# Reordering the slots of a pipelined attention stage: input transposes first, the maximum turned in another PSUM bank, rows loaded nine slots ahead

### What does this kernel compute?

```python
x = x + tanh(g_xattn[0]) * xattn(layernorm(x), ctx, ctx, mask, ...)   # here
x = x + tanh(g_ffn[0]) * moe_ffn(layernorm(x), Wr, W1, W2)             # its layernorm and x @ Wr: here
...
def xattn(Q, K, V, mask, ...):
    q, k, v = heads(Q @ Wq.T + bq), heads(K @ Wk.T + bk), heads(V @ Wv.T + bv)
    scores = einsum('bhqd,bhkd->bhqk', q, k) / sqrt(16)
    scores = where(mask == 0, -1e9, scores)
    attn = softmax(scores, axis=-1)
    return merge(einsum('bhqk,bhkd->bhqd', attn, v)) @ Wo.T + bo
```

### What does the change do?

The rows of x are loaded nine slots ahead on four semaphores of their own, apart from the context, which stays at eight; the rows no longer wait for a transpose. TensorE turns the maximum of batch s early in slot s, in the bank `pvbank` in place of `fbank`, transposes the inputs ahead of the value projection, and waits for the maximum's copy before it weighs. ScalarE copies the inputs' high parts ahead of the values. VectorE's two chains of statistics are interleaved. The maximum's parts are still made by VectorE.

```diff
--- before.py
+++ after.py
@@ -155,18 +155,18 @@
     return mm
 
 
-AHEAD_LOAD, AHEAD_STATS, AHEAD_TURN, AHEAD_V = 8, 7, 6, 2
+AHEAD_ROW, AHEAD_LOAD, AHEAD_STATS, AHEAD_TURN, AHEAD_V = 9, 8, 7, 6, 2
 
 
 def slots(eng, n):
 
 
-    for s in range(-AHEAD_LOAD, 4):
+    for s in range(-AHEAD_ROW, 4):
         yield s, s % 4, s // 4
-    with eng.Fori(1, n // 4 - 2) as j:
+    with eng.Fori(1, n // 4 - 3) as j:
         for r in range(4):
             yield 4 * j + r, r, j
-    for s in range(n - 8, n + 2):
+    for s in range(n - 12, n + 2):
         yield s, s % 4, s // 4
 
 
@@ -185,6 +185,7 @@
         self.pair = 2 * j + k // 2
         self.buf = (k // 2) % 2
         self.quad = j + k // 4
+        self.turn = k % 4
 
 
 def cross_attention(nc, ctx, K):
@@ -357,7 +358,8 @@
     mv1, mv2, ve1, ve2 = sb("mv1", [P, 2]), sb("mv2", [P, 2]), sb("ve1", [P, 1]), sb("ve2", [P, 1])
     rs1, sh1, rs2, sh2 = sb("rs1", [P, 1]), sb("sh1", [P, 1]), sb("rs2", [P, 1]), sb("sh2", [P, 1])
 
-    ld = [sem("ld0"), sem("ld1")]
+    rowl = [sem(f"row{i}") for i in range(4)]
+    ctxl = [sem("ctx0"), sem("ctx1")]
     stl = [sem("stack0"), sem("stack1")]
     negd = [sem("neg0"), sem("neg1")]
     zeroed = sem("zeroed")
@@ -438,12 +440,14 @@
                     sp.dma_start(qst[base:base + 2, at.buf, :, at.half * P:(at.half + 1) * P],
                                   nm[tt * H:(tt + 1) * H, :]).then_inc(negd[at.half], 16)
 
+            def load_row(at):
+                sp.dma_start(row(at.b), K.x[bass.ds(at.b, 1)].rearrange("a p d -> p (a d)")).then_inc(rowl[at.turn], 16)
             def load(at):
                 if not first(at.b, 2):
                     sp.wait_ge(tin, at.b - 1)
-                sp.dma_start(row(at.b), K.x[bass.ds(at.b, 1)].rearrange("a p d -> p (a d)")).then_inc(ld[at.half], 16)
                 sp.dma_start(cin[:, at.half, :], K.ctx[bass.ds(at.b, 1)].rearrange("a p d -> p (a d)")
-                             ).then_inc(ld[at.half], 16)
+                             ).then_inc(ctxl[at.half], 16)
                 zr = E * K.cap // n
                 sp.dma_start(K.parts[bass.ds(at.b * zr, zr), :].rearrange("r d -> (r d)").rearrange("(p k) -> p k", p=P),
                              zeros[:, :]).then_inc(zeroed, 16)
@@ -455,6 +459,8 @@
                 if r % 2 == 0 and inside(s + 2, n):
                     read_masks(Batch(r, j, 2))
                     read_stacks(s, Batch(r, j, 2))
+                if inside(s + AHEAD_ROW, n):
+                    load_row(Batch(r, j, AHEAD_ROW))
                 if inside(s + AHEAD_LOAD, n):
                     load(Batch(r, j, AHEAD_LOAD))
                 if inside(s + 1, n):
@@ -544,9 +550,9 @@
 
             def turn_inputs(s, at):
                 pe.wait_ge(xhs, at.b + 1)
-                pe.wait_ge(ld[at.half], 32 * (at.pair + 1))
-                if not first(s, 0):
-                    pe.wait_ge(nms, s + 1)
+                pe.wait_ge(ctxl[at.half], 16 * (at.pair + 1))
+                if not first(s, 3):
+                    pe.wait_ge(lgs, s - 2)
                 elif not first(at.b, 1):
                     pe.wait_ge(xlo, at.b)
                 for c in range(DC):
@@ -556,9 +562,11 @@
                                       K.ident[:, :])
                 mm.then_inc(tin, 1)
 
-            def weigh(at, u, buf):
+            def weigh(s, at, u, buf):
                 pe.wait_ge(exps, 2 * at.b + u + 1)
                 if u == 0:
+                    if inside(s, n):
+                        pe.wait_ge(nms, s + 1)
                     pe.wait_ge(vzs, at.b + 1)
                     if not first(at.b, 1):
                         pe.wait_ge(cos, at.b)
@@ -577,8 +585,6 @@
                 pe.wait_ge(ts, b + 1)
                 if inside(s + AHEAD_TURN, n):
                     pe.wait_ge(xlo, s + AHEAD_TURN + 1)
-                elif inside(s, n):
-                    pe.wait_ge(nms, s + 1)
                 else:
                     pe.wait_ge(lgs, b)
                 for c in range(DC):
@@ -616,28 +622,30 @@
                     mm = pe.matmul(obank[:, 0:D], coT[:, c * P:(c + 1) * P], wo[:, c, :], start=False, stop=c == DC - 1)
                 mm.then_inc(ymm, 1)
 
-            def turn_max(s, b):
+            def turn_max(b):
                 pe.wait_ge(nlo, b + 1)
-                if inside(s - 2, n):
-                    pe.wait_ge(lgs, s - 1)
-                else:
-                    pe.wait_ge(xlo, s + AHEAD_TURN + 1)
-                pe.matmul(fbank[0:2 * H, 0:P], parts[:, :, :, :].rearrange("p t l b -> p (t l b)"), identb[:, :],
+                if not first(b, 2):
+                    pe.wait_ge(cos, b - 1)
+                elif not first(b, 1):
+                    pe.wait_ge(nms, b)
+                pe.matmul(pvbank[0:2 * H, 0:P], parts[:, :, :, :].rearrange("p t l b -> p (t l b)"), identb[:, :],
                           start=True, stop=True).then_inc(ngm, 1)
 
             for s, r, j in slots(pe, n):
                 which, at = projection(s, r, j)
                 if inside(s - 1, n):
                     scores_turned(Batch(r, j, -1), 1)
+                if inside(s, n):
+                    turn_max(s)
+                if inside(s + AHEAD_TURN, n):
+                    turn_inputs(s, Batch(r, j, AHEAD_TURN))
                 if inside(s + AHEAD_V, n):
                     project_v(s, r, Batch(r, j, AHEAD_V))
-                if inside(s + AHEAD_TURN, n):
-                    turn_inputs(s, Batch(r, j, AHEAD_TURN))
                 if inside(s + 1, n):
                     scores(Batch(r, j, 1), 0)
                 if inside(s - 1, n):
-                    weigh(Batch(r, j, -1), 0, (r - 1) % 4)
-                    weigh(Batch(r, j, -1), 1, (r - 1) % 4)
+                    weigh(s, Batch(r, j, -1), 0, (r - 1) % 4)
+                    weigh(s, Batch(r, j, -1), 1, (r - 1) % 4)
                 if inside(s + 1, n):
                     scores(Batch(r, j, 1), 1)
                 if inside(s - 2, n):
@@ -650,8 +658,6 @@
                     route(s - 2)
                 if inside(s - 1, n):
                     out_project(s, s - 1)
-                if inside(s + 1, n):
-                    turn_max(s, s + 1)
 
         @block.scalar
         def _(act):
@@ -659,7 +665,7 @@
                 act.wait_ge(ngm, at.b + 1)
                 if not first(at.b, 1):
                     act.wait_ge(negd[1 - at.half], 16 * NEGS * (at.pair if at.half == 0 else at.pair + 1))
-                act.activation(nm[:, :], fbank[0:2 * H, 0:P], ACT.Copy).then_inc(nms, 1)
+                act.activation(nm[:, :], pvbank[0:2 * H, 0:P], ACT.Copy).then_inc(nms, 1)
 
             def exponents(b, u):
                 act.wait_ge(stmm, 2 * b + u + 1)
@@ -679,6 +685,8 @@
 
             def inputs_high(at):
                 act.wait_ge(tin, at.b + 1)
+                if not first(at.b, 4):
+                    act.wait_ge(vmm, at.b - 3)
                 act.activation(xT[:, at.buf, :, 0, :, at.half * P:(at.half + 1) * P],
                                fbank[:, :].rearrange("p (s c k) -> p s c k", s=2, c=DC), ACT.Copy).then_inc(xhi, 1)
 
@@ -722,10 +730,10 @@
                     max_out(Batch(r, j, 0))
                 if inside(s - 1, n):
                     exponents(s - 1, 1)
+                if inside(s + AHEAD_TURN, n):
+                    inputs_high(Batch(r, j, AHEAD_TURN))
                 if inside(s + AHEAD_V, n):
                     v_out(Batch(r, j, AHEAD_V), (r + AHEAD_V) % 4)
-                if inside(s + AHEAD_TURN, n):
-                    inputs_high(Batch(r, j, AHEAD_TURN))
                 if inside(s - 2, n):
                     normalise_out(s - 2)
                     t_out(s - 2)
@@ -743,17 +751,25 @@
             def residual(b):
                 dve.wait_ge(ymm, b + 1)
                 dve.scalar_tensor_tensor(row(b), obank[:, 0:D], g, row(b), ALU.mult, ALU.add).then_inc(xress, 1)
+            def stats_out(b):
                 dve.wait_ge(xress, b + 1)
+                if not first(b, 1):
+                    dve.wait_ge(mv2s, b)
+                dve.sem_inc(K.passed, 1)
+                dve.bn_stats(st2[:, :], row(b)).then_inc(bn2, 1)
+            def moments_out(b):
+                dve.wait_ge(bn2, b + 1)
                 if not first(b, 1):
                     dve.wait_ge(ln2s, 2 * b)
                 dve.sem_inc(K.passed, 1)
-                dve.bn_stats(st2[:, :], row(b)).then_inc(bn2, 1)
-                dve.wait_ge(bn2, b + 1)
-                dve.sem_inc(K.passed, 1)
                 dve.bn_aggr(mv2[:, :], st2[:, :]).then_inc(mv2s, 1)
 
             def unit_max(b, u):
                 dve.wait_ge(smm, 2 * b + u + 1)
+                if u == 0 and not first(b, 1):
+                    dve.wait_ge(nlo, b)
                 half = NB // 2
                 dve.tensor_reduce(negm[:, :, u * half:(u + 1) * half],
                                   sbank[:, :].rearrange("p (t i k) -> p t i k", t=2, i=half), AX.X, ALU.max, negate=True
```

(21 more changed lines are left out.)

### Where does the old version spend its time?

How to read it: one execution, slowest core, us unless ns; L and a number is a source line. 1 busy time by engine, 2 the same in 40 slices (tenths; PEclk the granted TensorE clock), 3 DMA queues, 4 the chain that set the end, 5 groups by cost and what they waited for, 6 DMA issues and landing times. The chain is left out here.

```text
span 3503.1 us, 92581 instructions
## 1 busy us (share of the span) xinstructions
PE 3002.4 (86%) x28905; PEld 2103.8 (60%) x29070; DVE 2298.8 (66%) x5092; ACT 1757.8 (50%) x3413; POOL 1077.3 (31%) x1990
## 2 busy tenths in 40 slices
PE   3999999999999811399999999988997997999998
PEld 2766767667777611166666666655664894555554
DVE  3888888889888788322222222226775337999997
ACT  1666666666666535322222222214553337888886
POOL 2222222222222147500111011007774902333333
PEclk8999999999999956699999999989998999999999
DMA  3455554455554323412222222113332552323332
GB/s 98 131 140 136 140 135 130 132 140 139 137 140 136 81 67 117 117 49 73 73 73 65 55 75 52 50 39 101 106 106 80 140 148 73 90 85 90 90 88 62
DMA packets 429002, 348.60 MB, mean 100 GB/s; under 512 B 197459, under 2 KB 404310, under 8 KB 428886
## 3 DMA queue, kind: packets, MB, share of 16 engines
q1 hardware_dynamic: 356342, 244.19, 26.9%
q10 hardware_dynamic: 56448, 54.54, 4.6%
q0 software_dynamic: 16096, 48.25, 4.4%
HBM read 164.73 MB, written 142.77 MB: 88 GB/s over the span
## 5 line engine op out<-in xcount | busy, mean ns | idle before, releaser
L1245 PE MATMUL d_hb<-d_tT,d_w 128*128 128x512 bf16 x1820 | 453.0, 384 | 145.1 <-DMA d_tT<-parts 109.0
L1303 DVE SCALAR_TENSOR_TENSOR d_hT<-d_hb,d_hT 128x512 bf16<-128x512 f32 x320 | 221.3, 691 | 540.6 <-ACT d_hT L1283 540.6
L1283 ACT ACTIVATE d_hT<-d_hb 128x512 bf16<-128x512 f32 x320 | 191.0, 597 | 546.9 <-PE d_hb L1245 546.9
L1257 PE MATMUL d_yb<-d_w,d_hT 128*128 128x256 bf16 x3840 | 458.4, 273 | 0.0
L1257 PEld LDWEIGHTS d_yb<-d_w,d_hT 128*128 128x128 bf16 x3840 | 375.8, 98 | 94.9 <-issue 0.5
L1245 PEld LDWEIGHTS d_hb<-d_tT,d_w 128*128 128x128 bf16 x1920 | 186.1, 99 | 331.3 <-issue 135.4
L758 DVE TENSOR_REDUCE a_negm<-a_s 128x8 f32<-128x1024 f32 x256 | 311.8, 1218 | 9.5 <-PE a_s L513 9.0
L669 ACT ACTIVATE a_pT<-a_st,a_maddT 128x1024 f32<-128x1024 f32 x256 | 285.2, 1114 | 18.6 <-PE a_st L527 17.6
L1867 PE MATMUL h_bank<-h_xT,h_wf 128*128 128x512 bf16 x960 | 249.9, 380 | 26.4 <-DMA h_xT<-parts 16.3
L1879 PE MATMUL h_bank<-h_wp,h_hT 128*128 128x256 bf16 x2048 | 265.1, 273 | 0.7 <-DVE h_hT L2088 0.7
L483 POOL TENSOR_SCALAR a_ve<-a_mv 128x1 f32<-128x1 f32 x128 | 24.3, 190 | 778.3 <-DVE a_mv L753 778.3
(11 more groups left out here) (291 smaller groups left out, 6473.4 us busy)
## 6 DMA issues: line engine op xcount, KB each, us to landing
stacked<-a_stg SPq DMA_DIRECT2D x256, 128.0 KB
a_qst<-stacked SPq DMA_DIRECT2D x128, 192.0 KB
a_kst<-stacked SPq DMA_DIRECT2D x128, 192.0 KB
parts<-a_zeros SPq DMA_DIRECT2D x128, 160.0 KB
eout<-d_ys ACTq DMA_DIRECT2D x40, 512.0 KB
xres<-x SPq DMA_DIRECT2D x128, 128.0 KB
a_cin<-ctx SPq DMA_DIRECT2D x128, 128.0 KB
stacked<-a_stg ACTq DMA_DIRECT2D x128, 128.0 KB, 2.3
```

The lines of the kernel that those rows point to most:

```text
L1245: mm = pe.matmul(bank[:, 0:G], w1[:, ep, wp, c * FF + f * P:c * FF + (f + 1) * P], tT[:, p, tp, c, :], start=k == 0, stop=k == 5)
L1257: mm = pe.matmul(yb[s][:, 0:D], hT[:, f % RING, hp, s * P:(s + 1) * P], w2[:, ep, wp, f * D:(f + 1) * D], start=f == 0 and hp == 0 and wp ...
L1283: act.activation(hT[:, f % RING, 0, :], hb[f % 2][:, 0:G], ACT.Relu).then_inc(hh, 1)
L1303: dve.scalar_tensor_tensor(hT[:, f % RING, 1, :], hb[f % 2][:, 0:G], 0.0, hT[:, f % RING, 0, :], ALU.max, ALU.subtract).then_inc(hl, 1)
```

### How long did it take before?

| | |
|---|---|
| median of 3 | 3514.03 us (3506.92 to 3515.98) |
| profiled execution | 3505.04 us, span 3503.1 us |
| attention stage with its setup | about the first 1200 us of the span, granted clock 0.98 to 1.00 in its steady part |
| one slot | 600 us / 67 = 8.96 us, 128 slots |
| eight score matmuls of one half batch | 0.40 us |
| busy in 700 to 1000 us: ScalarE, GpSimd | 188.16, 74.68 of 300 us |
| share of the 16 DMA engines in that window | 0.51 |

### What happened to the run time?

New time over old: 0.9844, so faster.

The changed kernel took 3457.15 us in the median (3452.36 to 3462.85, 4 runs), against 3512.68 for the kernel before on the same chip: a ratio of 0.9844, 95% interval 0.9823 to 0.9865, or 55 us less (47 to 62). The profiled execution took 3462.85 us, span 3461.2. The last router logits, which end the attention stage, started at 1193.03 us of the span, before the change at 1239.89.

The account below looks back on a forecast made before the run. TensorE was taken to become the attention stage's limit: 8.18 us of work plus small gaps, about 8.4, with allowance 8.45 us per slot. Saving 0.5 us over 128 slots, 64 us, gave 3450 us, between 3422 and 3487.

Parts of the forecast that it names:

- VectorE's idle time of 0.88 us a slot goes, and is not paid in full: Attention stage: earlier rows and interleaved statistics end 58.9 us of VectorE waits in 600; VectorE alone could take 8.1 us.
- TensorE's wait ahead of the value projection, 0.59 us a slot, is filled: Attention stage: the maximum's matmul and four input transposes fill TensorE's 39.5 us wait in 600 for the residual.
- TensorE becomes the limit; slot 8.45 us: Attention stage: TensorE, full of work, sets the slot; 8.45 us instead of 8.96 saves 0.5 us per slot.
- small gaps: TensorE in the attention stage: gaps on top of 8.18 us of work per slot, giving about 8.4 us.
- The second normalisation comes later, 0.05 to 0.1 us: Attention stage: behind interleaved statistics it comes later against an earlier TensorE; 0.05 to 0.1 us allowed for its transpose.
- The maximum's chain could bind: Attention stage: exponentials, weighing and the maximum's placing wait behind its copy; 0.6 us more per slot would give about 3525 us.

Follow-up runs that it names:

- TensorE's half alone: Attention stage alone with only TensorE's and ScalarE's new order and the maximum's other bank, rows eight ahead, statistics in turn, against the stage with the whole change: 1279.12 us.

### Why was the prediction right, and where a size was off?

The prediction said faster, 3450 us in 3422 to 3487; the kernel took 3457.15, against 3512.68 before. The likeliest case was 64 us less, the measured one 55 (47 to 62).

The main cause: before the change a slot of this stage is one loop through two engines. VectorE writes the residual; then TensorE makes the value projection and the scores, while VectorE makes two chains of statistics; the first maximum starts when the later of the two is done, and from there VectorE runs almost without a gap to the next residual. The change shortened both sides of the stretch from the residual's end to the first maximum, from 2.10 us to 1.58 in the mean. The rest of the slot grew from 6.92 to 7.05 us, so the slot went from 9.02 to 8.63, and 0.39 us times 128 slots is 50 us.

That both sides had to be shortened is shown by halves. With VectorE's half alone (rows one slot earlier, statistics interleaved) the kernel was 22 us faster than before (ratio 0.9936, 0.9913 to 0.9958): the stretch was 1.77 us, TensorE's side. The other runs were of the attention stage alone, with all that follows it left out; with the whole change it took 1242.0 us. With TensorE's half alone it took 1279.1 us; the stretch was 2.03 us, VectorE's side. Of VectorE's half, each piece is needed: the stage took 1290.8 us with the rows loaded eight slots ahead instead of nine, and 1266.7 with the statistics one chain after the other. The two pieces hang together: with the rows nine slots ahead the interleaving gained 25 us (1266.7 to 1242.0), with the rows eight ahead it lost 12 (1279.1 to 1290.8), since the late row's statistics then stand ahead of the other chain.

Once both sides are short, a third path sets the pace in part of the slots. SyncE's queue issues the reads of the stacked queries and keys, in order, behind the writes of the slot before, for whose data it waits on VectorE and ScalarE (30.7 and 48.1 us in 600); in the stage alone the reads then take 4.4 to 4.7 us to land, the scores wait for them, and VectorE's next staged parts follow from the scores. There the landing of the stacked keys is 19.5% of the chain of work that ended last (400 to 1000 us). This is read from the trace; no run moved the reads.

Point by point:

- "VectorE's idle time of 0.88 us a slot goes, and is not paid in full": right. Of 58.9 us of waits in 600 us, 7.6 were left, but 38.0 us of waiting for the scores came in their place. (Of the 26.3 us that the prediction put down to loads, the row gives 20.4 to a load and 4.5 to no wait that the profile shows.)
- "TensorE's wait ahead of the value projection, 0.59 us a slot, is filled": right, it fell from 39.5 us to 0.1 in 600 us. Filled alone it pays little (a slot of 8.89 us in the stage alone against 9.02 in the kernel before, whose stage was not run alone), since VectorE's statistics then end last.
- "TensorE becomes the limit; slot 8.45 us", since TensorE was taken to be full of work: half right. TensorE's scores do come last at the first maximum, but TensorE is not full: it was busy 287.96 of 300 us, and stood idle 12.6 us in 600 ahead of the scores and 11.8 ahead of the input transposes. The slot came out 0.18 us longer than forecast, and two terms were missing. The scores wait for the stacked keys by DMA, 12.4 us in 600 us, 0.18 us a slot; the prediction had no such term, for the wait did not stand among those shown before the change. And the part from first maximum to residual, carried over at its old length, grew by 0.13: the weighing stands behind the scores on TensorE, so once the scores come last the reciprocal, which needs the weighing, starts 1.91 us after the first maximum in the mean, where it had started 1.81 us after it. In the other runs too this part is 7.04 or 7.05 us where TensorE alone sets the first maximum, and 6.86 or 6.87 where VectorE does.
- The size: these two terms come to 0.31 us, by which the slot is estimated at 8.32 us without them. The forecast's 8.45 held allowances, for TensorE's "small gaps" (8.18 to 8.4) and for the second normalisation, that covered part of what it didn't name. It also took the old slot for 8.96 us, a count of slots, where the starts give 9.02. So the direction and the main path were foreseen; that the time came within 7 us of the forecast is in part luck.
- "The second normalisation comes later, 0.05 to 0.1 us": too much. TensorE's transposes of it waited 0.1 us in 600.
- "The maximum's chain could bind": it did not. No wait for its copy stands ahead of the weighing.

Interleaving the statistics, with the rows in time, brought its 25 us by filling VectorE's own pauses. In turn, an instruction that waits for the one just before it stands idle for 0.15 to 0.19 us, three times in a slot; interleaved, the four start 0.3 us apart and end 1.1 us after the residual instead of 1.9. The Trainium skill's page "VectorE: DVE Perf Modes", in "The DRAIN you can't avoid", measures a chain of copies with and without semaphores alike and says that the semaphore costs nothing extra. For these short instructions the runs here differ: a wait for the preceding result is seen as idle time in every slot, and 25 us of the stage went with it. Whether the pause is the semaphore's or the engine's own was not separated.

Open: what an earlier read of the stacked keys would gain. Taking the zero fill of a later stage's buffer, 160 KB a slot, out of the traffic left their wait at 11.0 us in 600 and the stage at 1244.0 us, so the zero fill is not the reason. Nor are the writes that the reads need: the last of them was issued 12 us before the reads. Which piece of TensorE's half (the transposes moved forward, or the maximum turned in another bank) brings what was not separated either.

### What carries over to other kernels?

Where two busy engines hand work to each other once per step, follow the loop instead of adding up idle times: take the instruction where the two paths part, the one where they meet, and compare both paths. A gain on one path is worth only as much as it was the later one, so two changes may each bring little alone and more together; and what used to be hidden on the path that becomes the later one (here a reciprocal behind matmuls) has to be added to the new step. Look for a third path once the two are short: here it ran through the queue that issues the transfers. A load that comes one slot too late can eat all of the gain, the more when the instruction that waits for it stands first in an in-order queue; so an order that is better with the data in time (25 us here) can be worse with the data late (12 us).

### What was not expected of the hardware?

Pauses of 0.15 to 0.19 us between a VectorE instruction and the next one that reads its result added up to 38 us in 600 with the two chains of statistics in turn, and one independent instruction in between hid them; 25 us of a 1267 us stage went with them. Cutting the traffic by 14% (143 to 123 GB/s) did not bring a late DMA in earlier.
